# Batch 0's stack filled straight from SBUF, and the loads of weights and x moved to another queue

**Trace summary.** How to read it: one execution, slowest core, us unless ns; L and a number is a source line. 1 busy time by engine, 2 the same in 40 slices (tenths; PEclk the granted TensorE clock), 3 DMA queues, 4 the chain that set the end, 5 groups by cost and what they waited for, 6 DMA issues and landing times.

```text
span 233.8 us, 5527 instructions
## 1 busy us (share of the span) xinstructions
PE 196.9 (84%) x1734; PEld 148.3 (63%) x1734; DVE 168.7 (72%) x354; ACT 137.9 (59%) x311; POOL 71.8 (31%) x86
## 2 busy tenths in 40 slices
PE   0621898957699999999799979997999799999884
PEld 0500254634478877887588758875887588777774
DVE  7721865886637798779877987798779977843572
ACT  2200155946559478946794679476856785688050
POOL 4240001000344047405540474036412741245050
PEclk9999999988979999999999999999999999999999
DMA  5669564698715254526252535254525452010011
GB/s 140 208 170 219 133 185 125 192 301 250 188 39 140 79 140 126 142 80 181 79 137 79 147 114 137 79 137 123 137 79 137 123 137 79 1 48 0 3 45 46
DMA packets 28500, 28.66 MB, mean 123 GB/s; under 512 B 3410, under 2 KB 24582, under 8 KB 28486
## 3 DMA queue, kind: packets, MB, share of 16 engines
q1 hardware_dynamic: 27926, 26.66, 43.1%
q0 software_dynamic: 560, 1.84, 2.2%
HBM read 18.44 MB, written 9.91 MB: 121 GB/s over the span
## 4 chain that ended last, share of the span: by engine, by line
PE 59%; DVE 16%; DMA 10%; SPq 6%; issue 4%; ACT 4%; ACTq 0%; DVEq 0%
PE ps_ctx L450 12%; PE ps_down L476 11%; PE ps_exp L431 10%; PE ps_max L419 9%; DMA stack<-parts_dram 5%; DVE maxima L703 5%; PE ps_up L466 4%; PE ps_down L466 3%; DVE q_parts L695 3%; PE ps_up L399 2%; PE ps_turn L408 2%; SPq L203 2%; PE ps_turn L458 2%; DMA down_raw<-in_down_t 2%; DMA parts_dram<-q_parts 2%
## 5 line engine op out<-in xcount | busy, mean ns | idle before, releaser
L703 DVE TENSOR_REDUCE maxima<-ps_max 128x2 f32<-128x512 f32 x128 | 85.8, 682 | 37.0 <-PE ps_max L419 35.7
L613 ACT ACTIVATE probs<-ps_exp 128x512 f32<-128x512 f32 x128 | 75.6, 600 | 35.8 <-PE ps_exp L431 32.7
L419 PE MATMUL ps_max<-stack 97*128 97x256 bf16 x256 | 52.7, 290 | 11.5 <-DMA stack<-parts_dram 8.0
L431 PE MATMUL ps_exp<-stack 99*128 99x256 bf16 x256 | 52.0, 286 | 7.0 <-DMA stack<-neg_max_rows 4.4
L353 POOL TENSOR_TENSOR hid_lo<-hidden,hid_hi 128x512 fp32r<-128x512 f32 x29 | 37.0, 1277 | 37.3 <-ACT hid_hi L628 36.9
L419 PEld LDWEIGHTS ps_max<-stack 97*128 97x128 bf16 x256 | 25.0, 103 | 20.6 <-issue 9.8
L450 PE MATMUL ps_ctx<-probs,v_ones 128*32 128x256 f32 x512 | 36.6, 405 | 0.0
L431 PEld LDWEIGHTS ps_exp<-stack 99*128 99x128 bf16 x256 | 17.7, 100 | 24.0 <-issue 16.8
L476 PE MATMUL ps_down<-down_sign,hid_hi 128*128 128x256 f32 x112 | 30.9, 307 | 0.0
L476 PE MATMUL ps_down<-down_sign,hid_lo 128*128 128x256 f32 x112 | 28.1, 282 | 0.0
L360 POOL TENSOR_TENSOR out_all<-out_all,x_all (+1 forms) x7 | 8.9, 1271 | 59.1 <-DVE out_all L753 59.1
(11 more groups left out here) (70 smaller groups left out, 292.9 us busy)
## 6 DMA issues: line engine op xcount, KB each, us to landing
stack<-parts_dram SPq DMA_DIRECT2D x16, 384.0 KB
stack<-parts_dram SPq DMA_DIRECT2D x48, 128.0 KB
parts_dram<-q_parts SPq DMA_DIRECT2D x17, 192.0 KB, 2.1
parts_dram<-q_parts SPq DMA_DIRECT2D x17, 128.0 KB, 1.9
parts_dram<-q_parts SPq DMA_DIRECT2D x34, 64.0 KB, 1.8
out<-out_all POOLq DMA_DIRECT2D x7, 256.0 KB, 2.6
up_raw<-in_up_t SPq DMA_DIRECT2D x2, 512.0 KB, 3.4
down_raw<-in_down_t SPq DMA_DIRECT2D x2, 512.0 KB, 4.0
```

Of the source, the lines that this page charges most:

```text
L419: mm = nc.tensor.matmul(ps_max[h % 2][:, t * T:(t + 1) * T], stack[r][0:K_MASKED, QUERY, h, t * P:(t + 1) * P], stack[r][0:K_MASKED, KEY, ...
L431: mm = nc.tensor.matmul(ps_exp[h % 2][:, t * T:(t + 1) * T], stack[r][0:K_ALL, KEY, h, t * P:(t + 1) * P], stack[r][0:K_ALL, QUERY, h, :], ...
L613: nc.scalar.activation(probs[:, h, :], ps_exp[h % 2][:, :], ACT.Exp, scale=SCALE).then_inc(exp_done, 1)
L703: nc.vector.reduce_max(maxima[:, h // HALF, h % HALF, :], ps_max[h % 2][:, :].rearrange("p (t k) -> p t k", t=TT), AX_X).then_inc(maxed, 1)
```

**Starting point.**

| what | before |
|---|---|
| three timed runs, us | 232.79, 234.17, 235.05 |
| median, us | 234.17 |
| profiled execution: its own time / span, us | 235.46 / 233.8 |
| PE (matmul) busy | 196.9 us, 84% |
| DVE (VectorE) busy | 168.7 us, 72% |
| ACT (ScalarE) busy | 137.9 us, 59% |
| POOL (GpSimd) busy | 71.8 us, 31% |
| hardware DMA queue, share of 16 DMA engines | 43.1%, 26.66 MB |
| one part store, issue to landing | 1.8 to 2.1 us |
| load of half the up / down weights, 512 KB | 3.4 / 4.0 us |

**Reference program.**

```python
q = transpose(x) @ Wq.T                       # B=16, T=256, D=128, heads NH=8, dk=16
scores = q_h @ q_h.T / sqrt(dk)               # keys and values are the queries
logits = (scores * mask_key + (1 - mask_key) * -1e30) * mask_row
ctx = softmax(logits) @ q_h
a = transpose(ctx @ Wo.T)                     # (B, 128, 256)
hidden = relu((a @ sign(up).T) * up_scale)    # 256 -> 1024
out = x + (hidden @ sign(down).T) * down_scale * output_scale
```

**Modification.** Batch 0 no longer goes through DRAM. Twelve DMAs copy its parts from `q_parts` into the stack, six on SyncE's queue and six on ScalarE's, and two more set its mask rows. VectorE masks batch 0's x instead of GpSimd; x and mask of batches 0 and 1 are loaded one at a time. Batch 2's projection and its split are put behind batch 0's scores, and its store and load behind batch 0's second maxima. The weights and the x of later batches are loaded by GpSimd's queue, each behind a wait on a count of maxima (`maxed`) or exponents (`exp_done`). ScalarE makes the signs of the up weights in slot 0 and of the down weights in slot 1.

```diff
+        def copy_part(queue, n, side, block):
+            queue.dma_start(stack[0][block * DK:(block + 1) * DK, side, :, :],
+                            q_parts[0][:, n, :]).then_inc(first_copied, 16)
...
         # SyncE, first()
-                load_x(0, 2, x_first)
-                sp.dma_start(mask_first[:, :, :], mask[0:2, :].partition_broadcast(P)).then_inc(x_first, 16)
-                sp.dma_start(wq_d[:, :], wq_by_dim).then_inc(weights_loaded, 16)
+                sp.dma_start(x_all[:, 0, :], x[0]).then_inc(x_first, 16)
                 sp.dma_start(mask16[:, :], mask).then_inc(mask_loaded, 16)
-                sp.dma_start(wq_h[:, :], wq_by_head).then_inc(weights_loaded, 16)
-                load_x(2, 6, x_second)
+                sp.dma_start(x_all[:, 1, :], x[1]).then_inc(x_next, 16)
                 sp.wait_ge(mask_rows_made, 1)
+                sp.wait_ge(constants_set, 1)
+                for side, rows in ((KEY, neg16), (QUERY, r16)):
+                    row = rows[0:1, :].rearrange("p (a t) -> p a t", a=1).broadcast_to([1, NH, T])
+                    sp.dma_start(stack[0][EDGE:K_MASKED, side, :, :], row).then_inc(first_copied, 16)
+                sp.wait_ge(q_mid_done, 1)
+                for side, block in ((KEY, 0), (QUERY, 0), (KEY, 1), (QUERY, 2)):
+                    copy_part(sp, MID, side, block)
+                sp.wait_ge(q_lo_done, 1)
+                for side, block in ((KEY, 5), (QUERY, 4)):
+                    copy_part(sp, LO, side, block)
                 for row, rows in ((R_ROW, r16), (NEG_ROW, neg16)):
                     sp.dma_start(edges[:, row, :], rows[:, :]).then_inc(mask_stored, 16)
-
+                store_parts(1, 1)
                 sp.wait_ge(mask_stored, 2 * 16)
-                load_mask(2, 6, x_second)
+                sp.dma_start(mask_all[:, 2:4, :],
+                             edges[2:4, R_ROW, :].partition_broadcast(P)).then_inc(x_second, 16)
                 sp.wait_ge(constants_set, RING)
-                store_parts(0, 0)
-                store_parts(1, 1)
-                for r in range(RING - 1):
-                    load_edge(r, r)
-                sp.wait_ge(parts_stored[0], 64)
-                load_stack(0, 0)
+                load_edge(1, 1)
                 sp.wait_ge(parts_stored[1], 64)
-                load_stack(1, 1)
-                store_parts(2, 0)
+                load_keys(1, 1)
+                load_queries(sp, 1, 1)
                 load_maxima(0, 0, 0)
-                sp.wait_ge(parts_stored[0], 128)
-                load_stack(2, 2)
...
         # SyncE, slot()
                 if 0 in steps:
                     load_maxima(b, r, 1)
-                if isinstance(b, int) and b < 2:
-                    load_weights(b, 0)
+                    if isinstance(b, int) and b == 0:
+                        load_edge(2, 2)
+                        store_parts(2, 0)
+                        sp.wait_ge(parts_stored[0], 64)
+                        load_keys(2, 2)
+                        load_queries(sp, 2, 2)
...
         # GpSimd, first()
+                pool.wait_ge(mask_stored, 2 * 16)
+                load_x(4, 8, x_third)
+                load_mask(4, 8, x_third)
+
+                for k in range(TT):
+                    pool.wait_ge(maxed, NH // 2 + 2 * k)
+                    pool.dma_start(up_raw[:, k, :], up_t[k * P:(k + 1) * P, :]).then_inc(up_loaded, 16)
...
         # GpSimd, slot()
+                if isinstance(b, int) and b == 0:
+                    pool.wait_ge(exp_done, 1)
+                    pool.dma_start(wo[:, :], wo_t).then_inc(wo_loaded, 16)
...
                     mask_x(b4, r4 % 2, mask_all)
                     copy_x(b3, r3 % 2)
+                    if isinstance(b, int) and b == 0:
+                        load_down(0)
+                        load_down(1)
+                    if isinstance(b, int) and b == 1:
+                        load_mask(8, B, x_rest)
+                        load_x(8, 12, x_rest)
+                        pool.wait_ge(exp_done, NH + NH // 2)
+                        load_x(12, B, x_rest)
...
         # TensorE, first()
-                pe.wait_ge(weights_loaded, 32)
+                pe.wait_ge(wq_d_loaded, 16)
                 project_q(0, 0, ps_up)
                 project_q(1, 1, ps_down)
+                pe.wait_ge(weights_loaded, 16)
                 project_v(0, 0)
                 project_v(1, 1)
-                pe.wait_ge(q_rest_done, 1)
-                project_q(2, 0, ps_up)
                 pe.wait_ge(ident_made, 1)
                 for h in range(NH):
                     score_max(0, 0, 0, h)
...
                         pe.wait_ge(v_done, 2)
                         turn_maxima(0, 0)
+                        pe.wait_ge(q_rest_done, 1)
+                        project_q(2, 0, ps_up)
...
         # ScalarE, slot()
-                    if isinstance(b, int) and b == 1 and h < 4:
+                    if isinstance(b, int) and b == 0 and h >= 4:
                         act.wait_ge(up_loaded, 32)
...
-                    if isinstance(b, int) and b == 2 and h < 4:
+                    if isinstance(b, int) and b == 1 and h >= 4:
                         act.wait_ge(down_loaded, 32)
...
         # ScalarE, first()
+                act.dma_start(mask_first[:, 0, :], mask[0:1, :].partition_broadcast(P)).then_inc(x_first, 16)
+                act.dma_start(wq_d[:, :], wq_by_dim).then_inc(wq_d_loaded, 16)
+                act.dma_start(mask_first[:, 1, :], mask[1:2, :].partition_broadcast(P)).then_inc(x_next, 16)
+                act.dma_start(wq_h[:, :], wq_by_head).then_inc(weights_loaded, 16)
+                act.dma_start(x_all[:, 2:4, :], x[2:4].rearrange("b p t -> p b t")).then_inc(x_second, 16)
                 q_high(0, 0, None, ps_up)
+                act.wait_ge(q_hi_done, 1)
+                for side, block in ((KEY, 2), (KEY, 3), (KEY, 4), (QUERY, 1), (QUERY, 3), (QUERY, 5)):
+                    copy_part(act, HI, side, block)
                 q_high(1, 1, None, ps_down)
                 values(0, 0)
                 values(1, 1)
-                q_high(2, 0, 1, ps_up)
                 copy_maxima(0, 0)
+                act.wait_ge(first_copied, FIRST_COPIES * 16)
+                q_high(2, 0, None, ps_up)
...
         # VectorE, first()
-                for r in range(RING):
-                    nc.vector.memset(stack[r][EDGE:K_ALL, KEY, :, :].bitcast(F32), TWO_ONES).then_inc(constants_set, 1)
+                constant_rows(0)
+                constant_rows(1)
+                dve.wait_ge(x_first, 32)
+                nc.vector.tensor_tensor(x_masked[0][:, :], x_all[:, 0, :], mask_first[:, 0, :],
+                                        ALU.mult).then_inc(first_masked, 1)
```

More of the change, by code:

```diff
@@ L28 @@
 STACK_LOADS = 5
+FIRST_COPIES = 14
 UP_AT = {7: 0, 8: 1, 10: 2, 11: 3}
@@ L134, in attention_ffn @@
         weights_loaded, wo_loaded = sem("weights_loaded"), sem("wo_loaded")
-        x_first, x_second, x_rest = sem("x_first"), sem("x_second"), sem("x_rest")
+        x_first, x_next, x_second = sem("x_first"), sem("x_next"), sem("x_second")
+        x_third, x_rest = sem("x_third"), sem("x_rest")
+        wq_d_loaded, first_masked, first_copied = sem("wq_d_loaded"), sem("first_masked"), sem("first_copied")
         mask_loaded, mask_stored = sem("mask_loaded"), sem("mask_stored")
@@ L173, in attention_ffn, with part_rows, part_repeated, load_queries @@
         on_gpsimd = (1,)
+        def part_rows(b, at, times):
+            return parts[b, at * DK:(at + times) * DK, :].rearrange("(s d) (h t) -> (d h) s t", s=times, h=NH)
+        def part_repeated(i, n, times):
+            return q_parts[i][:, n:n + 1, :].broadcast_to([P, times, T])
+        def copy_part(queue, n, side, block):
+            queue.dma_start(stack[0][block * DK:(block + 1) * DK, side, :, :],
+                            q_parts[0][:, n, :]).then_inc(first_copied, 16)
+        def load_queries(queue, b, r):
+            for at, row in ((0, AT_HI - 1), (2 * DK, AT_HI - 1), (4 * DK, AT_LO)):
+                queue.dma_start(stack[r][at:at + 2 * DK, QUERY, :, :],
+                                parts[b, row * DK:(row + 2) * DK, :]).then_inc(stack_loaded[r], 16)
         def pipeline(engine, first, slot, last):
@@ L198, in store_parts, with store_part @@
             def store_parts(b, i):
[L200 to L203, removed]
+                def store_part(b, i, n, at, times):
+                    sp.dma_start(part_rows(b, at, times), part_repeated(i, n, times)).then_inc(parts_stored[i], 16)
                 sp.wait_ge(q_hi_done, b + 1)
                 sp.wait_ge(q_mid_done, b + 1)
-                store(MID, AT_MID, 2)
-                store(HI, AT_HI, 3)
-                store(HI, AT_LAST_HI, 1)
+                store_part(b, i, MID, AT_MID, 2)
+                store_part(b, i, HI, AT_HI, 3)
+                store_part(b, i, HI, AT_LAST_HI, 1)
                 sp.wait_ge(q_lo_done, b + 1)
```

(71 more changed lines are left out.)

**Forecast.** Where the change acts, transfers were taken to bind, not an engine: no scoring before batch 0's stack is in place. 234.2 - 7 + 1.5 - 2 gave 226.7 us; the forecast was 226.8, range 223.5 to 230.5.

**After the run.** Run time went up by 1.2%.

| | before | after |
|---|---|---|
| timed runs, us (eleven of each) | 232.09 to 235.05 | 233.65 to 240.06 |
| median, us | 233.15 | 236.88 |
| profiled execution: its own time / span, us | 235.46 / 233.8 | 235.36 / 233.7 |

The ratio is 1.0119, with a 95% interval of 1.0073 to 1.0164: the kernel became slower by 1.2%. The ratio compares the means and leaves out three runs of the kernel after (237.37 to 240.06 us) that lie more than 1.5% above its fastest one; the medians in the table, with all runs, are 1.6% apart. So this pair of traces shows how an early lead is lost, not the difference between the medians.

What follows compares the result with a forecast made beforehand.

Steps and rivals of the forecast that it cites:

- the head start: Batch 0's start: without the DRAM round trip, first score near 12 us, first exponent score near 21, 7 us earlier.
- the maxima behind a stack load: Early batches: another 1 to 2 us lost when batch 1's maxima queue behind batch 2's stack.
- The first two terms of the sum: Early batches: less 7 us for the earlier first exponent score, plus 1.5 for batch 1's maxima queueing behind batch 2's stack.
- with the weights off SyncE's queue, about 2 us back: TensorE's later waits, for maxima rows and ScalarE's signs, shrink with the weights off SyncE's queue: about 2 us back.
- The signs' wait of 1.3 us: TensorE's later wait for ScalarE's signs of the down weights, 1.3 us, was to shrink.
- the waits for rows of maxima: TensorE's later waits for maxima rows, 4.4 us, were to shrink.
- its strongest way to a slower kernel: First three batches: maxima transfers land several microseconds late beside the other queue's 2 MB; ScalarE stands at signs; 236 us.
- all slower outcomes together: Whole kernel: slower by over 1%, chance 0.03.
- the wait for ScalarE's signs: Part of the slower way, first three batches: with maxima late, ScalarE stands at the signs, costing the whole gain.

**Why the prediction was wrong.**

**The main cause.** The prediction was 226.8 us (its terms add up to 226.7), faster by 3%; the kernel took 236.88, slower by 1.2%. The weights and the x and masks of later batches, moved to GpSimd's queue, ran beside the small transfers that the next score waits for, and these landed late. With these loads left out of the changed kernel (which then computes with other numbers) it took 228.95 us, 1.8% less than the kernel before. With batch 0 still going through DRAM and only the loads of the weights, scales and batches 8 to 15 moved to GpSimd's queue, it took 237.97, 2.35% more. With batch 0 copied directly and all of these loads kept on SyncE's queue, it took 233.31, the same as before (ratio 1.002). So the bulk costs most of the head start on either queue, and on GpSimd's about 1% more than on SyncE's.

**Right in kind, too large: the head start.** The prediction had the first score near 12 us and the first exponent score near 21. They came at 15.20 and 22.58, against 21.87 and 28.21 before. The 12 was too early because each of the twelve direct copies took 0.6 us to issue where 0.45 was reckoned, so that the last issue ended at 11.37 us, and the first score began 3.8 us after that where 2 was reckoned (TensorE waited for the copies 2.7 us). Between the two scores 1.4 us more went to a wait for batch 2's masked x, whose projection the change puts there. The head start was 5.6 us where 7 was forecast.

**Right in kind, too small: the maxima behind a stack load.** The prediction took 1 to 2 us for batch 1's maxima queueing behind batch 2's stack. With all bulk loads left out that wait was 3.2 us; with the direct copy and the bulk in SyncE's queue it was 6.24, with half the up weights in front of the maxima as well. In the whole change it was 1.55 us, after 2.6 us had already been lost on batch 0's second maxima. The first two terms of the sum, less 7 and plus 1.5, give 5.5 us of gain; with the bulk left out the kernel was 4.6 us faster than the kernel before (233.5 us in that series). So these two were not far out as long as no bulk ran.

**Wrong: "with the weights off SyncE's queue, about 2 us back", and no term for the bulk in the other queue.** This step failed. It counted what leaves SyncE's queue and, from the first exponents on, put at nothing what the same bytes do to the transfers beside them. They go through the same DMA engines, and from 24 to 32 us, where the kernel before had room, the engines' share went from 0.60 to 0.97. Instead of giving 2 us back, the 4.25 MB on GpSimd's queue cost 3.0%, about 7 us (ratios to the kernel before of 1.0119 with them and 0.9816 without), and 1.0%, about 2.3 us, more than the same loads on SyncE's queue (1.002). The signs' wait of 1.3 us did go; the waits for rows of maxima did not shrink from 4.4 us, they grew to 8.3. The Trainium skill, page "DMA: Bandwidth & Descriptors", section "Issuing engines are not separate DMA queues", says that DMAs from the scalar, sync and GpSimd engines run on the same 16 DMA engines and interleave, whoever issued them. The traces agree: a 4 KB transfer was issued at 25.17 and used at 31.21 us on ScalarE's own queue, and issued at 25.20 and used at 30.95 on SyncE's, beside the same bulk loads. The prediction named this mechanism as its strongest way to a slower kernel, with 236 us, and gave all slower outcomes together 3 chances in 100; the wait for ScalarE's signs, which it made a part of that way, did not come. The chance was far too low: 768 KB of stack, 0.75 MB of x and masks and 1 MB of weights were issued between 16.6 and 24.3 us, and the order of these issues stood in the diff.

**The arithmetic of the lead.** In the pair of traces, the first exponents of a batch come 5.6 us earlier in batch 0, 0.2 us later in batch 1 and 2.6 us later in batch 2. By batch 4 the kernel after is 2.1 us ahead again, for there the kernel before has waits of its own (1.3 us for the signs, 1.8 us for maxima) and a stretch at the lower clock (its up products at 65 us took 0.42 us each instead of 0.28). Then 1.6 us are lost within batch 5, where TensorE waits 0.9 us for VectorE's maxima and 0.6 us for their split, and the rest by the end. The loss within batch 5 is not the bulk's: with the bulk left out the lead falls there as well, from 8.2 to 6.8 us. That kernel's lead is 7.1 us at batch 3 and 6.4 at the end.

**Not the main cause: SyncE's order, and the mean clock.** Moving the maxima of the first three batches to ScalarE's queue left the time at 236.81 us, though this says nothing of the order when the engines are free: with the bulk left out, the 3.2 us behind batch 2's stack remained. The mean granted clock does not order the times either: runs of the kernel before with a mean of 0.94 took 232.7 to 233.5 us, and those with 0.993 took 230.3 to 234.8. Within the early stretch the clock does go with the waits (0.87 from 20 to 60 us in the kernel after, 0.96 before and with the bulk left out), so a part of what the waits cost may be paid in slower products; no run separates the two. What stays open is how much of the difference between the measured times lies in stretches that this pair of traces happens to show equal, and what the change would bring with the bulk spread thinly over later slots; no such kernel was run.

**What to carry to other kernels.**

Another queue brought no bandwidth here, only another order of issue: before moving bulk beside latency-bound transfers, read the DMA share of that very stretch, and add the bytes that the faster start will bring together. A wait on a count of maxima or exponents says when a load may start, not that the engines are free then. When a small transfer is late, first ask whether the engines are full (here 0.97) before giving it a queue of its own. And an early lead is not a gain yet: here 5.6 us at batch 0 were gone by batch 1.

**What the runs showed of the hardware.**

TensorE ran its first scores at the lower of its two levels, 1.2 GHz, although the granted-clock column says 1.00 there: a pair of score matmuls took 0.61 to 0.64 us and later 0.38. In the kernel before, the scores begin at 21.87 us and the short pairs at 37.61. In the kernel after they begin at 15.20 and 39.02; it had begun scoring 6.7 us earlier, but had stood still for 2.6 us around 29 us. With the bulk left out they begin at 15.28 and 31.44. The early lead is thus worked off at the lower level. The level also came back after waits: after the 6.24 us in which TensorE stood still in the kernel with all loads on SyncE's queue, its pairs went from 0.38 back to 0.60 to 0.63 us, and there the column says 0.50 (38 to 42 us). All this fits with waits prolonging the slow stretch; no run changed the waits alone.

A small conversion on VectorE took more than seven times its usual 0.28 us. In the kernel after:

```profile
74.33 0.28 DVE L740 CAST q_parts<-q_rest 128x256 bf16<-128x256 f32 x1
...
84.77 0.75 POOL L375 DMA_DIRECT2D out<-out_all  x1 [0.74 <-POOL out_all L373]
85.23 2.12 DVE L740 CAST q_parts<-q_rest 128x256 bf16<-128x256 f32 x1
85.55 0.68 POOL L315 TENSOR_TENSOR x_masked<-x_all,mask_all 128x256 f32 x1
...
86.16 0.40 POOL L320 COPY x_copy<-x_all 128x256 f32 x1
```

It began 0.3 us before the end of a DMA issue of GpSimd's, and ended at 87.35, in the last of GpSimd's four operations on x. In the kernel before the same CAST began at 87.32, took 0.28 us, and GpSimd's first operation on x began at 87.43; there the subtraction behind it took 1.13 us instead of 0.43. So the two together took 1.2 us longer in the kernel after, which fits with the 1.6 us lost in batch 5. Near 110 us both kernels have the long form (2.04 and 2.03 us), there begun 0.1 us after GpSimd's first operation on x and not during the DMA issue. Near 133 us the two are unequal again (1.13 us before, 1.80 after). So it seems to depend on a few tenths of a microsecond between two engines. The Trainium skill, page "SBUF — State Buffer", section "SBUF: two separate sides", says that VectorE and GpSimd share one pair of ports as an exclusive lock, and that whichever starts first has it for its whole instruction while the other is blocked; of VectorE's operations it names those in a two-port mode or with two SBUF inputs. The trace agrees with a block, but shows one that lasted for more than one GpSimd instruction, and not whether this CAST runs in such a mode. No run here moved GpSimd's work to test it, so the cause of the long CAST is argued and not shown.
